# First Sinkhorn steps of the next quarter moved to the end of the one before it

## The diff under test

In VectorE's queue `first` is split into `first_logits` and `first_sums`; both, with the first iteration, leave the head of the quarter and stand, for quarter q+2, among the last norms of quarter q. The norms and Sinkhorn units get a new order: the norm of the sixth tile goes behind the mixing of the next quarter. ScalarE's exponentials of the first step stand between the turned rows, those of the absorbing step ahead of the second group's up chunks. GpSimd still does the fourth stream; its `finish` of tile 4 stands ahead of it, and those of tiles 5 and 6 ahead of the last inverse deviation.

```diff
...
                 for t in range(GT, QT):
                     add_beta(t)
                 inverse_deviation(n + 4, 4)
-                inverse_deviation(n + 5, 5)
+                finish(n + 4, 4)
                 for t in range(GT):
                     ahead(t)
                     if more and not prepares and t:
...
                 if prepares:
                     inverse_rms(q + 2, RING + LOOPT * (q + 1), 0)
                     inverse_rms(q + 2, RING + LOOPT * (q + 1), 1)
+                inverse_deviation(n + 5, 5)
                 inverse_deviation(n + 6, 6)
-                finish(n + 4, 4)
+                finish(n + 5, 5)
+                finish(n + 6, 6)
                 inverse_deviation(n + 7, 7)
-                for t in range(GT + 1, QT):
-                    finish(n + t, t)
+                finish(n + 7, 7)
             with pool.Fori(0, NQ - 2) as q:
                 quarter(q, q % 2, True, True)
...
                 act.wait_ge(sk_ready, SKA * q + k)
                 nc.scalar.activation(o, i, func).then_inc(sk_act, 1)
-            def sink_first(q):
+            def sink_logits(q):
                 sink(q, 1, soft[:, :, :, :], soft[:, :, :, :], ACT.Exp)
                 sink(q, 2, kt[:, :, :, :], lzr[:, :, :, :], ACT.Exp)
+
+            def sink_kernel(q):
                 sink(q, 3, kep, lz[:, :, :, :], ACT.Exp)
             def sink_absorb(q):
                 sink(q, 4, lns[:, :, :, :], uv[:, :, :, :], ACT.Ln)
                 sink(q, 5, kep, lz[:, :, :, :], ACT.Exp)
-            sink_first(0)
+            sink_logits(0)
+            sink_kernel(0)
             for l in range(LC):
                 out_of(N_G1 + l, gT[:, 0, l, :], PB[(N_G1 + l) % 4][:, :])
             for n, use in enumerate(SPLIT):
...
                         if c == GATES_AT:
                             act.wait_ge(gate_ps, NG * q + g + 1)
                             copy(gts, RB[0:2 * NE, :]).then_inc(gT_ok, 1)
-                        if more and (g, c) == (1, ABSORB_AT):
-                            sink_absorb(q + 1)
                         if more and (g, c) == (1, BRANCH_AT):
                             branch_T(ring, 0)
                         if more and (g, c) == (1, BRANCH_AT + 2):
...
                         high_rows(q, 1)
                         for j in range(GT):
                             parts(q, 1, j)
+                        if more:
+                            sink_absorb(q + 1)
                 if prepares:
                     high_rows(q + 1, 0)
                     for j in range(GT):
                         parts(q + 1, 0, j)
-                    sink_first(q + 2)
+                        if j == 1:
+                            sink_logits(q + 2)
+                        if j == 2:
+                            sink_kernel(q + 2)
                 elif more:
                     high_rows_and_parts(q + 1, 0)
             high_rows_and_parts(0, 0)
-            sink_first(1)
+            sink_logits(1)
+            sink_kernel(1)
             with act.Fori(0, NQ - 2) as q:
                 quarter(q, RING + LOOPT * q, q % 2, True, True)
             quarter(NQ - 2, RING + LOOPT * (NQ - 2), (NQ - 2) % 2, True, False)
...
             link(v.reciprocal(gsig[:, 2:3], gsig[:, 2:3]))
             link(v.tensor_scalar(gsig[:, 3:4], gsig[:, 2:3], -1.0, 1.0, ALU.mult, ALU.add))
-            def first(q):
-
-                n = [0]
-
-                def step(i, wait=True):
+            n = [0]
+
+            def served(q, kk):
+                dve.wait_ge(sk_act, SKA * q + kk)
+
+            def first_logits(q):
+
+                n[0] = 0
+
+                def step(i):
                     n[0] += 1
                     i.then_inc(post, 1)
-                    if wait:
-                        dve.wait_ge(post, POST * q + n[0])
-
-                def served(kk):
-                    dve.wait_ge(sk_act, SKA * q + kk)
+                    dve.wait_ge(post, POST * q + n[0])
                 dve.wait_ge(lg_rd, q + 1)
                 dve.wait_ge(rms_ok, 2 * (q + 1))
...
                 dve.wait_ge(sk_ready, SKA * q + 2)
                 step(v.tensor_reduce(red[:, 1, :, :], lzr[:, :, :, :].rearrange("p t i j -> p t j i"), AX.X, ALU.max))
                 v.tensor_tensor(lz[:, :, :, :], lzr[:, :, :, :], cols, ALU.subtract).then_inc(sk_ready, 1)
-                served(2)
+
+            def first_sums(q):
+
+                def step(i):
+                    n[0] += 1
+                    i.then_inc(post, 1)
+                    dve.wait_ge(post, POST * q + n[0])
+
+                served(q, 2)
                 step(v.tensor_reduce(red[:, 0, :, :], kt[:, :, :, :], AX.X, ALU.add))
                 step(v.reciprocal(uv[:, 0, :, :], red[:, 0, :, :]))
-                served(3)
+                served(q, 3)
                 step(v.tensor_tensor(kt[:, :, :, :], kep, uv[:, 0, :, :].unsqueeze(3).to_broadcast([P, QT, NS, NS]), ALU.mult))
                 step(v.tensor_reduce(red[:, 1, :, :], kt[:, :, :, :].rearrange("p t i j -> p t j i"), AX.X, ALU.add))
                 step(v.reciprocal(uv[:, 1, :, :], red[:, 1, :, :]))
...
                 v.tensor_scalar(coef[:, :, 0:16:NS + 1], coef[:, :, 0:16:NS + 1], gsig[:, 3:4], None, ALU.add).then_inc(coef_st, 1)
                 dve.wait_ge(coef_st, n + 3)
-            first(0)
+            first_logits(0)
+            first_sums(0)
             softmaxes(0)
             iterations(0, 0, 1)
             units(0, 0, ABSORB)
...
                 v.tensor_scalar(z[:, t % 4, :], z[:, t % 4, :], mv[:, t % 4, 0:1], lnr[:, t % 2, 1:2],
                                 ALU.subtract, ALU.mult).then_inc(nrm_ok, 1)
-            def quarter(q, par, more):
+            def quarter(q, par, more, prepares):
                 def sinkhorn(c, count):
...
                     else:
                         mixing(q, t, par)
-                def ahead(t):
-                    if more:
-                        mixing(q + 1, t, 1 - par, RING + YT + LOOPT * q)
-
-                if more:
-                    first(q + 1)
-                    iterations(q + 1, 0, 1)
                 early(0, GT)
                 early(1, GT + 1)
                 routing(q, 0)
...
                 norm(q, 0)
                 if more:
                     softmaxes(q + 1)
+                sinkhorn(4, 1)
                 normalise(q, 0)
                 norm(q, 1)
-                sinkhorn(4, 1)
+                sinkhorn(5, 1)
                 normalise(q, 1)
-                sinkhorn(5, 1)
+                sinkhorn(6, 1)
                 norm(q, 2)
-                sinkhorn(6, 1)
-                sinkhorn(ABSORB - 1, 1)
+                sinkhorn(7, 1)
+                normalise(q, 2)
                 if more:
                     absorb(q + 1)
                 norm(q, GT - 1)
-                normalise(q, 2)
-                sinkhorn(ABSORB, 1)
+                sinkhorn(8, 1)
                 normalise(q, GT - 1)
-                sinkhorn(ABSORB + 1, 2)
+                sinkhorn(9, 1)
                 routing(q, 1)
-                sinkhorn(ABSORB + 3, UNITS - ABSORB - 5)
+                sinkhorn(10, 5)
                 norm(q, GT)
-                sinkhorn(UNITS - 2, 1)
-                norm(q, GT + 1)
-                sinkhorn(UNITS - 1, 1)
+                sinkhorn(15, 1)
+                normalise(q, GT)
                 if more:
                     last(q + 1)
-                for t in range(GT):
-                    ahead(t)
-                normalise(q, GT)
+                    for t in range(GT):
+                        mixing(q + 1, t, 1 - par, RING + YT + LOOPT * q)
+                norm(q, GT + 1)
                 norm(q, GT + 2)
                 normalise(q, GT + 1)
+                if prepares:
+                    first_logits(q + 2)
                 normalise(q, GT + 2)
+                if prepares:
+                    first_sums(q + 2)
+                    iterations(q + 2, 0, 1)
                 norm(q, GT + 3)
                 normalise(q, GT + 3)
-            with dve.Fori(0, NQ - 1) as q:
-                quarter(q, q % 2, True)
-            quarter(NQ - 1, (NQ - 1) % 2, False)
+            first_logits(1)
+            first_sums(1)
+            iterations(1, 0, 1)
+            with dve.Fori(0, NQ - 2) as q:
+                quarter(q, q % 2, True, True)
+            quarter(NQ - 2, (NQ - 2) % 2, True, False)
+            quarter(NQ - 1, (NQ - 1) % 2, False, False)
 _INS = ['x', 'itok_B_0_15', 'condB_codebook', 'L0_cond_weights', 'L0_ffn_W_res', 'L0_ffn_W_pre', 'L0_ffn_W_post',...
```

More of the change, by code:

```diff
@@ L261, in adaln_ffn @@
         BRANCH_AT = 4
-        ABSORB_AT = 1
         Z = 4
@@ L940, in hold @@
             def hold():
-                spot[0] += 1
+                spot[0] = 1 + spot[0] % 79
                 return v.memset(held[:, spot[0]:spot[0] + 1], 0.0)
```

## The program it belongs to

```python
def step(carry, _):                                  # Sinkhorn, 50 times on 4x4 matrices per row
    u, v = carry
    u = -logsumexp(Z + v[..., None, :], axis=-1)     # Z = H_res_logits / 0.1
    v = -logsumexp(Z + u[..., :, None], axis=-2)
...
h       = einsum('bct,bcd->bdt', x, cond_w[token])                       # layer 0
x_norm  = h * rsqrt(mean(h * h) + eps)
H_res   = (1 - g) * I + g * sinkhorn(x_norm @ W_res.T + H_res_base)      # 4x4 per row
H_pre, H_post = softmax(x_norm @ W_pre.T + ...), softmax(x_norm @ W_post.T + ...)
y       = (sum_n H_pre[n] * h_n) @ W_branch
x       = x + H_res @ streams(h) + y * H_post                            # "mixing"
...
w_eff   = quantised(weight + lora) + lora                                # layer 1
s       = x @ w_eff.T
shared  = relu(s @ up_w) ** 2 @ down_w
routed  = (s @ fc1 @ expert_w) * sum(top2(s @ gate_w)) @ fc2
out     = x + layernorm(shared + routed) * gamma + beta
```

## The kernel as it stood

| | value |
|---|---|
| time, median of 3 runs | 861.23 us |
| profiled execution: its own time / its span | 863.98 us / 862.3 us |
| PE busy | 734.9 us (85%) |
| DVE busy | 702.2 us (81%) |
| POOL busy | 426.7 us (49%) |
| ACT busy | 250.6 us (29%) |
| chain that ended last, by engine | DVE 37%, PE 36%, issue 21% |

### One profiled run, no edit

How to read it: one execution, slowest core, us unless ns; L and a number is a source line. 1 busy time by engine, 2 the same in 40 slices (tenths; PEclk the granted TensorE clock), 3 DMA queues, 4 the chain that set the end, 5 groups by cost and what they waited for, 6 DMA issues and landing times.

```text
span 862.3 us, 14026 instructions
## 1 busy us (share of the span) xinstructions
PE 734.9 (85%) x2938; PEld 491.3 (57%) x2938; DVE 702.2 (81%) x3157; ACT 250.6 (29%) x476; POOL 426.7 (49%) x546
## 2 busy tenths in 40 slices
PE   5888988028999999869999999699999779899993
PEld 3763456026756757546567575475685437556751
DVE  7899999999997999889989998899989996821013
ACT  2251345013313415323134163230341023213300
POOL 3123364267049706691398056922890459457005
PEclk9998999557999999989999999899999959999998
DMA  8211042000030100030121000200010002001001
GB/s 249 93 36 64 0 145 76 0 0 1 2 110 26 62 1 2 1 98 0 39 96 61 1 0 0 99 1 13 26 62 2 1 1 98 1 12 38 1 0 49
DMA packets 20200, 33.80 MB, mean 39 GB/s; under 512 B 3976, under 2 KB 5128, under 8 KB 20128
## 3 DMA queue, kind: packets, MB, share of 16 engines
q1 hardware_dynamic: 20128, 33.06, 11.5%
HBM read 24.66 MB, written 8.39 MB: 38 GB/s over the span
## 4 chain that ended last, share of the span: by engine, by line
DVE 37%; PE 36%; issue 21%; DVEq 3%; ACT 1%; POOL 1%; DMA 0%; POOLq 0%; ACTq 0%
PE sb L531 17%; DVE x L1121 10%; PE ub L531 9%; PE rb L531 8%; DVE uv L1150 5%; DVE red L1149 3%; DVE uv L1145 3%; DVE red L1143 2%; DVE kt L1141 2%; DVE kt L1147 2%; DVEq L1157 2%; DVE bst L1227 1%; DVE z L1225 1%; PE tb L531 1%; DVE lz L1095 0%
## 5 line engine op out<-in xcount | busy, mean ns | idle before, releaser
L531 PE MATMUL sb<-dn,rT 128*128 128x512 f32 x512 | 233.9, 604 | 0.0
L1121 DVE SCALAR_TENSOR_TENSOR x<-h,coef,x 128x128 f32<-128x128 f32 x384 | 164.8, 474 | 5.4 <-issue 4.7
L360 POOL TENSOR_TENSOR held<-none 128x1 f32<-128x1 f32 x84 | 18.8, 224 | 297.0 <-DVE mv L1230 229.8
L531 PEld LDWEIGHTS sb<-dn,rT 128*128 128x128 f32 x512 | 96.7, 192 | 101.1 <-issue 98.6
L531 PE MATMUL ub<-x1T_hi,w_hi 128*128 128x512 f32 x256 | 74.2, 413 | 19.3 <-ACT rT L892 13.4
L1149 DVE TENSOR_REDUCE red<-kt 128x16 f32<-128x64 f32 (+1 forms) x356 | 82.4, 267 | 2.5 <-DVE red L1149 0.9
L531 PE MATMUL ub<-plus,x1T_lo 128*128 128x128 f32 x128 | 30.2, 364 | 58.2 <-ACT x1T_lo L765 29.3
L912 ACT ACTIVATE rts<-rb,rw 128x512 f32<-128x512 f32 x32 | 22.0, 687 | 186.7 <-PE rb L531 186.7
L1225 DVE TENSOR_TENSOR z<-sb,rts 128x512 f32<-128x512 f32 x32 | 21.5, 672 | 65.2 <-issue 45.4
L1150 DVE RECIPROCAL uv<-red 128x16 f32<-128x16 f32 (+1 forms) x356 | 71.7, 239 | 1.6
L1145 DVE RECIPROCAL uv<-red 128x16 f32<-128x16 f32 (+1 forms) x356 | 71.7, 239 | 0.0
(11 more groups left out here) (197 smaller groups left out, 1383.6 us busy)
## 6 DMA issues: line engine op xcount, KB each, us to landing
xin<-in_x_dram SPq DMA_DIRECT2D x32, 256.0 KB, 5.0
x<-in_x_dram SPq DMA_DIRECT2D x32, 256.0 KB, 2.7
out_dram<-x SPq DMA_DIRECT2D x32, 256.0 KB, 2.0
dn<-in_L_ffn_up_w_dram SPq DMA_DIRECT2D x1, 2048.0 KB, 10.1
dn<-in_L_ffn_down_w_dram SPq DMA_DIRECT2D x1, 2048.0 KB, 10.4
h<-in_L_cond_weight_dram SPq DMA_DIRECT2D x1, 1024.0 KB, 8.7
z<-in_L_ffn_fc_w_dram SPq DMA_DIRECT2D x2, 512.0 KB, 7.7
rT<-in_L_cond_weights_dram SPq DMA_DIRECT2D x4, 64.0 KB, 4.7
```

The lines of the kernel that those rows point to most:

```text
L531: return nc.tensor.matmul(o, lhsT=l, rhs=r, start=start, stop=stop)
L1121: v.scalar_tensor_tensor(xs, src, c, xs, ALU.mult, ALU.add).then_inc(mix, 1)
```

## Forecast, written ahead of the run

VectorE was taken to set the pace in the loop; gains of 7 (absorbing step), 6 (quarters 0 and 1), 2 (quarter 2) and 5 us (tail) made 20, cut to 16 for new waits: 845 us, range 835 to 856.

## Measured

Run time went up by 2.6%.

The changed kernel takes 885.52 us (median of 4 runs, 882.56 to 886.46) where the kernel before takes 861.57 us (4 runs): ratio 1.0264, 95% interval 1.0244 to 1.0284. It is 24 us slower.

The account below looks back on a forecast made before the run.

Parts of the forecast that it names:

- the sum: Whole kernel: gains of 7 + 6 + 2 + 5 = 20 us, cut to 16 us for new waits.
- takes no work away; it can only shorten VectorE's waits and the tail: Whole kernel: premise that gains come only from shorter VectorE waits and a shorter tail; 16 us less forecast.
- lose 2 us, off the path: Up chunks behind the absorbing step's logarithm: TensorE may lose some 2 us, without lengthening the path.
- Absorbing step: ScalarE's logarithm no longer behind two up chunks: most of VectorE's 3.4 us goes, about 2.5 us in three quarters, 7 us.
- Ends of quarters 0 and 1: Logits partly fill VectorE's 5.4 + 1.6 us waits for GpSimd's deviation and root mean square: 2 x 3 us = 6 us.
- TensorE's 6.6 us: TensorE's wait while ScalarE awaits VectorE's logits: mostly moves, as the up projection starts later instead of halting.
- End of quarter 2: VectorE's wait before the mixing, taken as row-buffer refill behind a late finish: earlier finish gains about 2 us.
- the 5.62 us of the forecast: End of quarter 2: VectorE's wait before the mixing, as read from the trace; about 2 us to be gained.
- Tail: After the last norm: two of GpSimd's three finishes now go before it, 2 x 2.6 = 5 us gained.
- The rival that was named: ScalarE blocks at both new places, TensorE idles, clock falls: some 5 us per quarter, near 868 us; slower chance 0.11.

## Review

### Why the prediction was wrong

The forecast was 845 us, the measured time 885.5 us, 24 us above the kernel before instead of 16 us below it. The main cause is that VectorE's normalising of the third tile was moved 7 us ahead of the value that it reads from GpSimd; the second is that the norm of the sixth tile was moved behind 20 us of mixing while TensorE and ScalarE waited for it. Together they cost 2.7 per cent, some 23 us, and neither was in the sum. Of the gain that was forecast nothing is left over: with both calls moved back the kernel takes as long as before.

- **The main cause: the normalising of the third tile ahead of the absorbing step.** It reads an inverse deviation that GpSimd computes behind 15 us of branch input. VectorE idles 9.6 us there (in the quarter from 456 to 638 us), ScalarE 11.85 us in front of its logarithm, TensorE 10.2 us in front of its up chunks, and about as much in each of three quarters: 31.6 us of waits on TensorE in all. With this one call moved back the kernel took 872.4 us, 1.0085 of the kernel before instead of 1.0264; moved alone in the kernel before, it cost 12 us (ratio 1.0142); and with GpSimd's deviation put ahead of its branch input, VectorE and ScalarE left as changed, the ratio fell to 1.0129.
- **The second cause: the norm of the sixth tile behind the mixing of the next quarter.** It frees a bank of TensorE and a buffer of ScalarE. At the end of the third quarter TensorE waited 15.5 us for it and ScalarE 24.5 us. With this call moved back alone the ratio was 1.0139, some 11 us better. With both calls back it was 0.9995 (0.9981 to 1.0009): these two are the whole net loss.
- **The step that failed** is the premise that the change "takes no work away; it can only shorten VectorE's waits and the tail". That no work is added was right (VectorE is busy 694.7 us, 702.2 before). But an order of calls is also an order of waits. The sum priced what the move of the first Sinkhorn step fills, and took the two reordered calls as free: for new waits it took only 4 us off (20 to 16 us), and it halved the gain at the ends of the quarters because the sixth tile's normalising would wait for GpSimd. In the up chunks it let TensorE lose 2 us, off the path; TensorE lost 10 us in each of three quarters. The trace of the kernel before held the price: the deviation ends at 455.8 us, and the call was moved to about 448.8. GpSimd works its queue off in order: it starts the two short deviation instructions only at 464.57 us, though their input is there at 450.7 and VectorE stands idle for them from 455.8. The Trainium skill (PSUM — Partial Sum Buffer, Engine vs sequencer instructions) states that the queues of ScalarE, VectorE and GpSimd are strict FIFO; the trace agrees.
- **Absorbing step, 7 us forecast** from VectorE's shorter wait for ScalarE's logarithm. The wait itself went: in the kernel before it was 5.8, 3.4 and 5.1 us in the three quarters (the forecast took 3.4 for all), in the changed kernel 0.3 us in each. But VectorE won nothing: even with the two calls back it met a wait of 6.0 us for the deviation of the third tile a few calls later. The wait had not been for ScalarE alone; GpSimd was as late.
- **Ends of quarters 0 and 1, 6 us forecast**, 3 us of the 7 us in each that VectorE waits for deviations and the root mean square. At the end of quarter 1 these waits grew to 8.2 us in the changed kernel, 6.9 of them at the normalising of the sixth tile, and fell only to 5.7 us with the two calls back. The forecast had named this new wait and made it too small: the deviation stands not only behind GpSimd's streams, but also behind the low rows, which wait for ScalarE's copies, and the root mean square. That TensorE's 6.6 us would move rather than go was right: it waits 4.0 us for the turned rows instead.
- **End of quarter 2, 2 us forecast** from an earlier refill of a row buffer. VectorE's wait in front of the next quarter's mixing is gone, as said (it was 4.25 us; the 5.62 us of the forecast held an instruction too), but waits for deviations took its place: from the seventh tile's norm to that mixing VectorE waits 16.1 us in the changed kernel, 6.5 before, and 5.5 with the two calls back.
- **Tail, 5 us forecast** from two finishes ahead of the last norm. Right: from the last norm to the end 13.3 us before (848.98 to 862.3) and 8.7 us after (872.09 to 880.8), 4.6 us.
- **The rival that was named** (ScalarE blocks at both places, TensorE idles and falls to its lower clock, 868 us) saw what happened on TensorE, with too little for it and with the wrong engine as its cause. With the absorbing exponentials put back at their old place the kernel took 885.3 us, no better.

Open: why the rest of the change comes out even, with the tail 4.6 us better. With both calls back the first up chunks of the second group start 0.4 us later than before in quarter 0 (270.69 against 270.33 us) and 5.8 us later in quarter 1 (450.78 against 444.97), the last norm 4.9 us later (853.83 against 848.98), and the tail gives 4.5 us back. So some 5 us are lost in between. The waits for the two deviations, 6.0 and 4.4 us, are seen in that trace; taking them away as well was not tried. What the place of the first step's exponentials between the turned rows costs or brings by itself was not tried either.

### What to carry to other kernels

Before a call is moved in one engine's queue, look up in the trace when each value that it waits for is ready, on the engine that makes it, and what that engine has in its queue ahead of it; a reordering that adds no work can still add the difference in every pass of the loop. Do the same for what the call releases: here a norm that frees a bank stood behind 20 us of other work, and TensorE waited 15.5 us for it. A short wait at one engine can hide a longer one behind it: when the first is taken away, ask what the engine would meet next.

### What the runs showed of the hardware

A VectorE instruction that runs beside GpSimd can take several times its usual time. The normalising of a 128x512 tile takes 0.54 us as a rule (median of the 32 of the changed kernel), 1.47 us where GpSimd's add of a 128x512 tile began 0.08 us before it (465.36 and 465.44 us), and 2.73 us (from 451.55) in the run with GpSimd's deviation put ahead, beside an add of the branch input that took 2.39 us (from 451.62). In both it ends just behind GpSimd's instruction, 0.29 us (466.91 against 465.36 + 1.26 = 466.62 us) and 0.27 us (454.28 against 454.01 us). The Trainium skill (SBUF — State Buffer, SBUF: two separate sides) states that the two engines share a port pair under an exclusive lock, which some of VectorE's instructions need and which is held for a whole instruction. The trace agrees for the normalising. Not every instruction is hit: a pair of Sinkhorn products of 128x64 took 0.34 us with GpSimd idle (434.41 us) and 0.34 us beside its branch input (451.45 us). So a call that is moved out of one wait into the middle of GpSimd's work gives part of the gain back, here 2.2 us.

TensorE fell to the lower of its two clock levels, 1.2 GHz, after each of the long waits: behind 10.2 us idle a group of four up matmuls took 1.91 us instead of 1.07, at a granted clock of 0.50 (470.68 to 475.9 us), and behind 15.5 us idle the granted clock was 0.50 again (724.46 to 728.20 us). Over a whole execution the mean was 0.916 to 0.918 in the four runs of the changed kernel, 0.926 to 0.931 with both calls back, and 0.924 to 0.934 in the runs of the kernel before beside them.
